# A fused decoder block on one core: first input and packed constants from ScalarE's queue, one transfer a row of maxima, early register loads and a new order

## The chip, the core and the metric

One Trainium2 chip, one core. The metric is the device time of one execution in microseconds (us), the median of several; smaller is better. Engines are named as in the profile: PE is TensorE, DVE is VectorE, ACT is ScalarE, POOL is GpSimd, SP is SyncE.

## The reference

Three post-norm sublayers on x (8 batches of 256 rows, 256 columns). Cut to what matters:

```python
x = ln(x + attn(x))                    # 16 query heads, 4 key heads of 64, rotary, softmax
x = ln(x + xattn(ctx, x, mask))        # 4 heads; keys: 77 context rows and the 256 rows of x
x = ln(ffn_added(x))                   # 8 experts, top 2 of a gate, softmax of both logits

# attn: q, k = rope(x @ Wq), rope(x @ Wkv[:, :256]); v = x @ Wkv[:, 256:]
#       out = softmax(q k^T / 8) v @ Wo + bo
# xattn: z = layernorm(x) * ln_l_g + ln_l_b; c = layernorm(ctx) * ln_x_g + ln_x_b
#       q = rms(z Wq) * qn_g / 8; k = rms([c Wkv_k, z Wlkv_k]) * kn_g; v = [c Wkv_v, z Wlkv_v]
#       out = softmax(mask(q k^T)) v @ Wo + bo
# ffn:  w, sel = top_k(x @ gate_w.T, 2); w = softmax(w)
#       x + sum over both of w * (x @ expert_w[sel].T)
```

All in float32; the last line adds x inside the norm, as `_layernorm(x + ffn(x))`.

## The kernel before

The work is cut into named steps, one batch at a time, and each engine runs its own list of them. The table `ORDER` (line 70) gives the five lists by hand: `3.a_max:2:1/E` is batch 3, step a_max, group 2, head 1, into PSUM bank E. There is no scheduler: an engine runs its list front to back, and semaphores (`done[step]`) hold a step until what it reads is there and what it overwrites has been read. `emptied_by` (line 349) names the step that frees a bank. Seven banks A to G go round, bank Y gathers the attention's output product.

Float32 products are made of three passes over a high and a low part (`split_product`, lines 701 to 703, and 802 to 804 for Wo). ACT writes the high part, DVE or POOL the low one: x_hi (a_xhi) and x_lo (a_xlo, POOL), w_hi (w_high) and w_lo (w_lo on DVE, w_plo on POOL). Weights come in 14 loads through 4 staging slots (w_load on SP).

A batch has three stages. Stage a is self-attention: a_proj (12 products of 256 columns for each of K, V, 0 to 3), a_rope on DVE and a_rot on POOL (rotary), a_turn (PE transposes), a_hi on ACT and a_lo on DVE; then per group a_max (a first product whose row maxima DVE takes, a_mx), a_mrow (PE turns the maxima to 8 rows), a_neg (ACT), a_row (SP copies them with DMA into one partition of t2), a_scores, a_exp (ACT), a_pv, a_div (DVE), a_ot, a_wo. At the end a_res, a_st (statistics), a_rs (POOL), a_norm give x1. Stage b is cross-attention with the same parts: b_ln takes the statistics of x1, b_zrs (POOL) the root, b_z (DVE) the normalised z, b_zt turns it; b_chi waits for the gains and for b_ct; b_row is the row of maxima. Stage c is the router: c_gate, c_route (ranks by comparing all pairs of 8 logits, DVE), c_exp, c_w, c_count and c_pos (places). Stages of neighbouring batches are interleaved.

Batches 0 to 5 scatter their rows by expert into DRAM (c_scat on POOL, into xs). s_edge gives the ends of the eight regions, s_pad (SP) writes one tile of padding behind each, with its row number loaded into a register of SP. Then 16 pairs of tiles go through s_get (SP), s_turn (PE), s_hi, s_lo, s_mm (PE, the expert's column read with a register), s_ev, s_put; s_took (POOL) gathers the results, s_sum, s_st, s_y, s_out finish a batch. Batches 6 and 7 run all 8 experts densely (c_expert, c_acc, c_st, c_y, c_out). s_back brings the kept x2 in.

The register load of s_mm stands inside its loop over both tiles:

```python
def s_mm(b, i):
    pe.wait_ge(done["s_lo"], nth("s_lo", b, i))
    o = take(("s_mm", b, i))
    for j in range(2):
        col = nc.tensor.value_load(col_of[0:1, 2 * i + j:2 * i + j + 1], min_val=0, max_val=(E - 1) * D)
```

## Time and profile before

| what | value |
|---|---|
| median of 3 runs | 649.93 us (648.71 to 654.71) |
| the profiled execution | 650.21 us |
| its span, first to last instruction | 648.4 us |
| mean granted clock of TensorE | 0.975 of full speed |
| busy: PE, DVE, ACT, POOL | 596.8, 517.0, 361.2, 232.9 us |
| instructions | 13392 |

The span is what the trace shows; the time is measured around it. The clock has two levels, 2.4 GHz (1.00) and 1.2 GHz (0.50); a stretch's value is their mean. Busy time counts a product until its result is out, though the next one starts earlier. "issue" in the chain of waits is time in which the engine waited for nothing that the profile shows.

### The profile page before, as it was taken

The page shows a single profiled execution, that of the slowest core. Times are in us where ns is not written, and L with a number is a line of the kernel's source. Part 1 is how long each engine was busy: PE and PEld are TensorE (multiplying, and loading weights), DVE is VectorE, ACT ScalarE, POOL GpSimd, SP SyncE. Part 2 cuts the span into 40 slices and gives each one's busy share as a digit, 9 for nine tenths or more (in the row PEclk, how much of TensorE's full clock was granted, in tenths as well). Part 3 has the DMA queues.
Part 4 walks back from the last instruction along what each step waited for, and adds up shares of the span by engine and source line. Part 5 has one row for each costly group of instructions (what it writes and reads, how often), then busy time and mean ns, then how long its engine had stood idle before and what let it go on. Part 6 is the DMA issues. An engine that isn't in the chain of part 4 may idle for free.

```text
span 648.4 us, 13392 instructions
## 1 busy us (share of the span) xinstructions
PE 596.8 (92%) x4688; PEld 565.5 (87%) x4688; DVE 517.0 (80%) x1278; ACT 361.2 (56%) x694; POOL 232.9 (36%) x225
## 2 busy tenths in 40 slices
...
DMA packets 32769, 33.54 MB, mean 52 GB/s; under 512 B 7256, under 2 KB 29184, under 8 KB 32704
## 3 DMA queue, kind: packets, MB, share of 16 engines
...
q14 instruction: 26, 0.21, 0.1%
...
## 4 chain that ended last, share of the span: by engine, by line
PE 75%; DVE 12%; issue 5%; ACT 3%; POOL 2%; SPq 2%; DMA 1%; POOLq 0%; DVEq 0%; ACTq 0%
PE bank_B L779 3%; PE bank_Y L802 2%; PE bank_A L779 2%; PE bank_Y L804 2%; PE bank_C L779 2%; PE bank_Y L803 2%; PE bank_G L779 2%; DVE mx L1396 2%; PE bank_D L779 2%; PE bank_B L910 2%; PE bank_E L779 2%; PE bank_A L701 1%; ACT t L1049 1%; PE bank_F L779 1%; POOL prob L1293 1%
## 5 line engine op out<-in xcount | busy, mean ns | idle before, releaser
L1227 POOL TENSOR_TENSOR rot_c<-rot_c,rot_s 128x512 f32<-128x512 f32 x40 | 52.8, 1320 | 108.6 <-DVE rot_s L1379 107.9
L802 PE MATMUL bank_Y<-w_hi,att_hi 128*128 128x256 f32 x128 | 37.6, 293 | 0.0
L1273 POOL TENSOR_TENSOR ri<-ss,half_neg 128x8 f32<-128x8 f32 x16 | 26.1, 1645 | 27.8 <-DVE ss L1461 27.6
L803 PE MATMUL bank_Y<-w_lo,att_hi 128*128 128x256 f32 x128 | 35.8, 280 | 0.0
L804 PE MATMUL bank_Y<-w_hi,att_lo 128*128 128x256 f32 x128 | 35.8, 280 | 0.0
L1293 POOL DMA_INDIRECT prob<-ys,row_at x24 | 23.6, 982 | 29.9 <-DMA ys<-rot_s 21.5
L779 PEld LDWEIGHTS bank_B<-val,prob 128*128 128x128 f32 x224 | 26.3, 192 | 1.2 <-ACT prob L1064 1.0
L779 PE MATMUL bank_B<-val,prob 128*128 128x65 f32 x224 | 27.0, 274 | 0.0
L1248 POOL TENSOR_TENSOR rs_a<-ve_a,half_neg 128x2 f32<-128x2 f32 x8 | 5.7, 716 | 59.2 <-DVE ve_a L1352 59.2
L802 PEld LDWEIGHTS bank_Y<-w_hi,att_hi 128*128 128x128 f32 x128 | 24.1, 188 | 0.2
L803 PEld LDWEIGHTS bank_Y<-w_lo,att_hi 128*128 128x128 f32 x128 | 24.2, 189 | 0.0
L701 PE MATMUL bank_A<-w_hi,x_hi 128*128 128x256 f32 (+1 forms) x44 | 14.4, 328 | 10.5 <-POOL x_lo L1222 9.9
L804 PEld LDWEIGHTS bank_Y<-w_hi,att_lo 128*128 128x128 f32 x128 | 24.1, 188 | 0.0
L1290 POOL DMA_INDIRECT xs<-x,row_at x12 | 11.8, 985 | 28.7 <-DVE row_at L1610 25.9
L1211 POOL TENSOR_TENSOR w_lo<-arena,w_hi 128x1024 fp32r<-128x1024 f32 (+1 forms) x9 | 19.5, 2179 | 7.2 <-ACT w_hi L1008 7.1
L779 PE MATMUL bank_G<-val,prob 128*128 128x65 f32 x176 | 21.0, 272 | 0.0
L779 PEld LDWEIGHTS bank_G<-val,prob 128*128 128x128 f32 x176 | 20.5, 192 | 0.0
L1049 ACT ACTIVATE t<-bank_G 64x512 fp32r<-64x512 f32 x28 | 16.5, 591 | 5.8 <-PE bank_G L716 5.6
L701 PEld LDWEIGHTS bank_A<-w_hi,x_hi 128*128 128x128 f32 x44 | 9.6, 219 | 11.2 <-issue 11.2
L1049 ACT ACTIVATE t<-bank_B 64x512 fp32r<-64x512 f32 x28 | 16.6, 592 | 4.3 <-PE bank_B L716 3.8
L1049 ACT ACTIVATE t<-bank_C 64x512 fp32r<-64x512 f32 x28 | 16.6, 592 | 3.5 <-PE bank_C L716 3.1
L1064 ACT ACTIVATE prob<-bank_D 128x512 f32<-128x512 f32 x20 | 12.0, 600 | 10.4 <-PE bank_D L767 10.3
...
## 6 DMA issues: line engine op xcount, KB each, us to landing
...
t<-mrow SPq DMA_DIRECT2D x64, 2.0 KB
```

Source lines behind the costliest of these rows:

```text
L701: mm(o, l_hi, r_hi, start=start, stop=False)
L779: ins_ = mm(o[:, c:c + VW], prob[p][:, jt, h * N + it * P:h * N + (it + 1) * P], val[:, jt, g, :], start=(jt == 0), stop=(jt == NT - 1))
L802: mm(o, l_hi, r_hi, start=(g == 0 and it == 0 and p == 0), stop=False, skip_group_check=True)
L803: mm(o, l_hi, r_lo, start=False, stop=False, skip_group_check=True)
L804: ins_ = mm(o, l_lo, r_hi, start=False, stop=(g == HKV - 1 and p == 1), skip_group_check=True)
L910: ins_ = mm(o[:, c:c + VW], probx[0:m, jt, h * N + it * P:h * N + (it + 1) * P], valx[0:m, jt, 2 * p + h, :], start=(jt == 0), stop=(jt == ...
L1049: ins_ = run(dst[:, heads, :], src, ACT.Copy)
L1211: ins_ = tt(dst(w_lo), staged, dst(w_hi), ALU.subtract)
L1227: tt(rot[n % 2], rot[n % 2], rot_s[n % 2][:].rearrange("p t h d -> p (t h) d"), ALU.add).then_inc(done["a_rot"], 1)
L1273: tt(ri[n][:], ss[n][:], half_neg[:], ALU.pow).then_inc(done["b_ri"], 1)
L1293: return nc.gpsimd.indirect_dma_start(dst, None, rows, bass.IndirectOffsetOnAxis(ap=at, axis=0))
L1396: v.tensor_reduce(mx[g % 2][:, :, h], o[:, :].rearrange("p (t n) -> p t n", t=NT), AX.X, ALU.max).then_inc(done["a_mx"], 1)
```

## The change

1. The first x_t (a_first), the constants (consts) and the gains (gains) are issued by ACT. Three constant transfers become one (by_row: identity, cos, sin), 13 gains and three s_consts become two (same, broadcast to all partitions, and columns); only tri stays on SP.
2. a_row and b_row copy both tiles' maxima in one transfer: mx is laid out head by tile, and the row is [1, 8, 128].
3. s_turn loads both column numbers of its pair of tiles into registers; s_mm uses them.
4. s_pad becomes eight steps, so that others can stand between them.
5. b_ln goes: a_st computes ve["z"] from the variance of a's statistics, and b_z normalises x_n, not x1. a_ldn and s_back:1 wait for b_z in return.
6. c_route is cut in two: c_top (sum, two v.max, difference, for c_exp) and the ranks, which c_count and, in batches 6 and 7, c_w wait for.
7. All five lists of `ORDER` are new.

```diff
-            def a_row(b, g):
-                row = t2[g % 2][DH:DH + 1, :, :].bitcast(F32).rearrange("o h (t n) -> o t h n", t=NT)
-                for it in range(NT):
-                    sp.dma_start(row[:, it, :, :], mrow[it * G:(it + 1) * G, :].bitcast(F32)).then_inc(row_in[g % 2], 16)
+                row = t2[g % 2][DH:DH + 1, :, :].bitcast(F32).rearrange("o h (t n) -> o (h t) n", t=NT)
+                sp.dma_start(row, mrow[:, :].bitcast(F32)).then_inc(row_in[g % 2], 16)
...
+            def a_first(b):
+                nc.scalar.dma_start(x_t[:], ins["x_t"][b].rearrange("(k p) n -> p k n", p=P)).then_inc(done["a_first"], 16)
+            def consts(b):
+                nc.scalar.dma_start(by_row[:], ins["by_row"]).then_inc(c_in, 16)
+            def gains(b):
+                nc.scalar.dma_start(same[:], ins["same"].partition_broadcast(P)).then_inc(g_in, 16)
+                nc.scalar.dma_start(columns[:], ins["columns"]).then_inc(g_in, 16)
...
-            def s_pad(b):
+            def s_pad(b, e):
                 sp.wait_ge(done["s_edge"], 1)
...
             def s_turn(b, i):
...
+                column[i] = [nc.tensor.value_load(col_of[0:1, n:n + 1], min_val=0, max_val=(E - 1) * D)
+                             for n in (2 * i, 2 * i + 1)]
...
             def a_st(b):
-                stats("a", tiles_of(x_n), P, NT).then_inc(done["a_st"], 1)
+                stats("a", tiles_of(x_n), P, NT)
+                v.tensor_scalar(ve["z"][:], mv["a"][:, :, 1], 1.0 + LN_EPS, LN_EPS * LN_EPS, ALU.mult,
+                                ALU.add).then_inc(done["a_st"], 1)
-            def b_ln(b):
-                dve.wait_ge(done["a_norm"], nth("a_norm", b))
-                stats("z", tiles_of(x1), P, NT).then_inc(done["b_ln"], 1)
...
+            def c_top(b):
+                o = filled("c_gate", b)
+                link(v.tensor_reduce(lg[:], o[:, 0:NT * 2 * E].rearrange("p (t s e) -> p t e s", t=NT, s=2), AX.X, ALU.add))
+                for it in range(NT):
+                    ins_ = v.max(by_size[:, it, :], lg[:, it, :])
+                link(ins_)
+                v.tensor_tensor(top[:, 2, :], by_size[:, :, 1], by_size[:, :, 0], ALU.subtract).then_inc(done["c_top"], 1)
```

Of the new lists one line of DVE at the end of the kernel stands for many; b_res of batch 7 was behind 1.s_y:

```diff
-        0.s_sum 7.b_div:0 0.s_st 6.c_acc:5 6.c_acc:6 1.s_sum 7.b_div:1 0.s_y 1.s_st 7.b_otlo 6.c_acc:7 6.c_st 1.s_y
-        7.b_res 6.c_y 7.b_st 2.s_sum 7.b_x2 2.s_st 7.c_lo 3.s_sum 7.c_route 2.s_y 7.c_w 3.s_st 7.c_acc:0 7.c_acc:1
+        0.s_y 7.b_div:1 1.s_st 6.c_acc:6 7.b_otlo 6.c_acc:7 6.c_st 7.b_res 1.s_y 7.b_st 2.s_sum 7.b_x2 2.s_st 6.c_y
```

ACT at the start of the program, before (cf and c_hi are b_chi, w_hi a weight split):

```order
L1008 ACT_TABLE_LOAD
L1008 ACTIVATE w_hi<-arena 128x2x256
L1027 ACTIVATE x_hi<-x_t 128x512
L1008 ACTIVATE w_hi<-arena 128x2x512
L1008 ACTIVATE w_hi<-arena 128x2x256
L1090 ACTIVATE cf<-bank_B,lc_b,lc_g 128x77
L1091 ACTIVATE cf<-bank_B,lc_b,lc_g 64x77
L1093 ACTIVATE c_hi<-cf 128x77
L1094 ACTIVATE c_hi<-cf 64x77
```

And after (by_row holds the identity, cos and sin, same and columns the gains):

```order
L999 DMA by_row<-by_row_dram 128x384
L996 DMA x_t<-x_t_dram 128x2x256
L1002 DMA same<-same_dram 128x704
L1003 DMA columns<-columns_dram 128x11
L1029 ACT_TABLE_LOAD
L1029 ACTIVATE x_hi<-x_t 128x512
L1008 ACTIVATE w_hi<-arena 128x2x256
L1008 ACTIVATE w_hi<-arena 128x2x512
```

Four transfers stand in front of the table load, and x_hi is ahead of the first weight split.

SP at the last padding writes and batch 7's last row of maxima (L659 a_row, L618 and L619 s_get), before:

```order
L604 TENSOR_LOAD pad_at
L604 ISA x2
L605 ISA
L605 DMA xs<-bo 128x256
L659 DMA t_1<-mrow 1x4x128 x2
L618 TENSOR_LOAD row_of
L618 ISA x2
```

And after (L588 and L589 are s_pad, L644 is a_row):

```order
L588 TENSOR_LOAD pad_at
L588 ISA x2
L589 ISA
L589 DMA xs<-same 128x256
L644 DMA t_1<-mrow 1x8x128
L588 TENSOR_LOAD pad_at
L588 ISA x2
L589 ISA
```

The row, now one transfer, has moved ahead of the last three of the eight padding writes.

PE at the first s_mm, before (L972 is s_turn, L716 another transpose, L865 b_max, L979 the register load, L701 to L703 the products of s_mm):

```order
L972 MATMUL bank_A<-ident,k_0 128x128 x4
L716 MATMUL bank_G<-ident,att 128x128 x4
L865 MATMUL bank_B<-k1x,t1x 128x256 x2
L865 MATMUL bank_D<-k1x,t1x 128x256 x2
L979 TENSOR_LOAD col_of
L979 ISA x2
L701 ISA
L701 MATMUL bank_F<-w_hi,k_0 128x256
L702 REGISTER_ALU
L702 MATMUL bank_F<-w_lo,k_0 128x256
L703 MATMUL bank_F<-w_hi,k_0 128x256
```

And after, at the second s_turn (L958) with its loads (L961); L849 is b_max, L685 to L687 the first s_mm:

```order
L958 MATMUL bank_A<-by_row,k_0 128x128 x4
L961 TENSOR_LOAD col_of
L961 ISA x2
L961 TENSOR_LOAD col_of
L961 ISA x2
L849 MATMUL bank_F<-k1x,t1x 128x256 x2
L849 MATMUL bank_C<-k1x,t1x 128x256 x2
L849 MATMUL bank_B<-k1x,t1x 128x256 x2
L685 ISA
L685 MATMUL bank_E<-w_hi,k_0 128x256
L686 REGISTER_ALU
L686 MATMUL bank_E<-w_lo,k_0 128x256
```

Both loads of a pair of tiles follow its transposes, and none stands in front of the products.

## Rows read from the trace of the kernel before

**Rows 1.** The page: the chain that ended last, by engine.

```profile
PE 75%; DVE 12%; issue 5%; ACT 3%; POOL 2%; SPq 2%; DMA 1%; POOLq 0%; DVEq 0%; ACTq 0%
```

**Rows 2.** Stretches: us, busy time of PE, PEld, DVE, ACT, POOL, PEclk, DMA share, GB/s.

```profile
5.00:10.00 5.00, 0.12 (x1) 0.15 (x1) 2.92 (x8) 2.01 (x3) 3.30 (x5) 1.00 0.80 251
10.00:15.00 5.00, 5.00 (x26) 5.00 (x27) 2.94 (x5) 0.19 (x1) 0.68 (x1) 1.00 0.38 53
...
320.00:360.00 40.00, 40.00 (x323) 38.27 (x322) 36.44 (x83) 25.47 (x51) 12.54 (x13) 1.00 0.06 17
...
500.00:520.00 20.00, 15.33 (x105) 14.22 (x105) 13.35 (x38) 7.07 (x13) 3.74 (x4) 0.83 0.32 106
...
610.00:620.00 10.00, 2.79 (x16) 2.18 (x16) 8.67 (x29) 0.01 (x1) 5.32 (x6) 0.77 0.52 158
```

**Rows 3.** Timeline of the start: start us, us, what [idle before <-releaser].

```profile
0.74 0.46 SPq L570 DMA_DIRECT2D arena<-kv_dram  x1
...
2.58 0.37 SPq L646 DMA_DIRECT2D x_t<-x_t_dram  x1
3.68 0.63 ACT L1008 ACTIVATE w_hi<-arena 128x512 fp32r<-128x512 f32 x1 [1.66 <-DMA arena<-kv_dram]
...
7.23 0.63 ACT L1027 ACTIVATE x_hi<-x_t 128x512 fp32r<-128x512 f32 x1 [2.92 <-DMA x_t<-x_t_dram]
...
7.63 0.87 POOL L1248 TENSOR_TENSOR rs_c<-ve_c,half_neg 77x1 f32<-77x1 f32 x1 [1.32 <-DVE ve_c L1352]
...
9.88 0.55 PE L701 MATMUL bank_A<-w_hi,x_hi 128*128 128x256 f32 x1 [9.88 <-POOL x_lo L1222]
```

**Rows 4.** The start: ScalarE in the timeline, then the chain of waits.

```profile
15.02 0.42 ACT L1090 ACTIVATE cf<-bank_B,lc_b,lc_g 128x77 f32<-128x77 f32 x1 [4.83 <-DMA g_k<-g_k_dram]
...
12.13 2.87 DMA g_k<-g_k_dram
...
32.92 0.47 PE bank_C L766
```

**Rows 5.** The stall: L605, SP, and the chain from 506 to 592 us.

```profile
L605 SPq DMA_DIRECT2D xs<-bo x8: 332/332/387, 500.7 to 508.5; - x8
...
508.92 1.30 SPq L659 DMA_DIRECT2D t<-mrow  x2
...
by line: issue 13.2%; PE bank_C L910 6.4%; PE bank_F L701 3.7%; PE bank_B L701 3.6%; PE bank_A L701 3.4%; PE bank_G L701 2.8%; PE bank_C L701 2.8%; PE bank_A L779 2.3%; PE bank_E L701 2.3%; PE bank_F L702 2.2%; PE bank_F L703 2.2%; PE bank_
...
506.66 4.67 issue
```

**Rows 6.** PE's timeline in an s_mm, and its register loads by line.

```profile
585.02 0.39 PE L701 MATMUL bank_D<-w_hi,x_hi 128*128 x1 [0.28 <-issue]
...
585.72 0.28 PE L703 MATMUL bank_D<-w_hi,x_lo 128*128 x1
586.14 0.39 PE L701 MATMUL bank_D<-w_hi,x_hi 128*128 x1
...
L979 PEldq TENSOR_LOAD <-col_of x32: 296/302/605, 522.5 to 585.4; - x32
```

**Rows 7.** The statistics of x1 on DVE, grouped.

```profile
L1346 DVE BATCH_NORM_STATS2 st_z<-x x16: 403/412/428, 84.1 to 534.3; 128x6 f32<-128x256 f32 x16
...
L1350 DVE BATCH_NORM_AGGREGATE mv_z<-st_z x16: 148/166/184, 84.9 to 534.9; 128x2 f32<-128x6 f32 x16
```

**Rows 8.** Timeline at 613 to 619 us.

```profile
613.18 0.74 DVE L1356 TENSOR_SCALAR x_n<-x_n,mv_s,rs_s 128x256 f32<-128x256 f32 x2 [0.79 <-POOL rs_s L1248]
...
618.78 0.47 PE L716 MATMUL bank_A<-ident,x 128*128 128x128 f32 x1 [6.97 <-DVE x L1356]
```

**Rows 9.** PE's timeline at 77 to 82 us.

```profile
77.44 0.50 PE L749 MATMUL bank_A<-k,t 128*128 128x256 f32 x2 [0.77 <-ACT t L1049]
...
81.12 0.42 PE L703 MATMUL bank_A<-w_hi,x_lo 128*128 128x256 f32 x1
81.33 0.41 PE L701 MATMUL bank_A<-w_hi,x_hi 128*128 128x256 f32 x1
```

More of the change, by code:

```diff
@@ L108 @@
-        3.a_scores:0:0:0/F 3.a_scores:0:0:1/A 3.a_scores:0:1:0/G 3.a_scores:0:1:1/C 1.b_pv:1/E 3.a_turn:2/B
-        3.a_pv:0:0/F 2.b_ct/A 3.a_pv:0:1/G 3.a_mrow:1/C 3.a_max:2:0/E 3.a_max:2:1/D 1.b_ot/F 3.a_max:2:2/A
-        3.a_max:2:3/C 2.b_cproj/B 3.a_scores:1:0:0/G 3.a_scores:1:0:1/E 3.a_ot:0/D 1.b_wo/A 3.a_scores:1:1:0/C
-        2.b_zt/F 3.a_pv:1:0/G 3.a_scores:1:1:1/E 3.a_mrow:2/D 0.c_count/A 3.a_turn:3/C 4.a_turn:K/B 3.a_pv:1:1/F
-        3.a_wo:0 3.a_max:3:0/G 3.a_max:3:1/E 2.b_cturn/D 2.b_proj:q/A 3.a_max:3:2/F 2.b_proj:k/C 3.a_scores:2:0:0/G
@@ new lines @@
+        1.b_ot/E 3.a_max:2:1/G 3.a_scores:1:0:0/D 3.a_scores:1:0:1/A 3.a_max:2:2/F 3.a_scores:1:1:0/C 3.a_max:2:3/D
+        3.a_scores:1:1:1/B 3.a_ot:0/A 3.a_turn:3/G 3.a_pv:1:0/F 3.a_mrow:2/C 2.b_cproj/E 4.a_turn:K/B 3.a_max:3:0/D
+        3.a_max:3:1/A 3.a_max:3:2/F 1.b_wo/C 3.a_max:3:3/G 2.b_zt/D 3.a_wo:0 3.a_pv:1:1/A 2.b_cturn/F 2.b_proj:q/G
+        2.b_proj:k/D 3.a_scores:2:0:0/B 3.a_scores:2:0:1/E 3.a_ot:1/C 3.a_scores:2:1:0/A 2.b_proj:v/F 3.a_mrow:3/B
+        3.a_scores:2:1:1/E 3.a_pv:2:0/A 2.b_turn:q/C 3.a_wo:1 2.b_turn:k/G 3.a_pv:2:1/F 2.b_maxc:0/B 2.b_maxc:1/E
@@ new lines @@
+        4.a_scores:0:0:0/G 4.a_scores:0:0:1/A 2.b_scores:1:0/B 2.b_scores:1:1/D 4.a_scores:0:1:0/G 2.b_scores:1:2/A
+        4.a_scores:0:1:1/B 4.a_pv:0:0/D 4.a_mrow:1/C 4.a_turn:2/G 2.b_pv:1/E 4.a_pv:0:1/A 4.a_max:2:0/B 1.c_count/C
+        4.a_scores:1:0:0/D 4.a_max:2:1/F 2.b_ot/G 4.a_max:2:2/E 4.a_scores:1:0:1/A 4.a_scores:1:1:0/B
+        4.a_scores:1:1:1/D 4.a_max:2:3/F 4.a_ot:0/A 4.a_turn:3/B 4.a_pv:1:0/C 5.a_turn:K/D 4.a_wo:0 4.a_max:3:0/G
+        2.b_wo/E 3.b_ct/F 4.a_mrow:2/A 4.a_pv:1:1/C 3.b_zt/B 4.a_max:3:1/G 4.a_max:3:2/D 3.b_cproj/F 4.a_max:3:3/A
@@ new lines @@
+        5.a_scores:1:0:1/F 3.b_ot/A 5.a_scores:1:1:0/B 5.a_scores:1:1:1/C 5.a_max:2:3/E 5.a_turn:3/D 6.a_turn:K/F
+        3.b_wo/G 5.a_pv:1:0/B 4.b_cproj/A 4.b_zt/C 5.a_wo:0 5.a_pv:1:1/E 5.a_mrow:2/G 5.a_max:3:0/B 5.a_max:3:1/D
+        5.a_max:3:2/F 5.a_max:3:3/C 4.b_proj:q/G 4.b_cturn/E 4.b_proj:k/B 5.a_scores:2:0:0/D 5.a_scores:2:0:1/A
+        5.a_mrow:3/F 5.a_ot:1/C 5.a_scores:2:1:0/D 5.a_pv:2:0/E 4.b_turn:q/A 5.a_scores:2:1:1/G 4.b_proj:v/D 5.a_wo:1
+        3.c_x2t/F 4.b_maxc:0/C 4.b_turn:k/E 5.a_pv:2:1/B 3.c_gate/G 2.c_count/D 5.a_scores:3:0:0/A 5.a_scores:3:0:1/F
```

615 lines of the change are left out of this document (298 added, 317 removed).

## The prediction

> **What bounds the kernel now.** I read the page's shares first, then the stretches, then the chain of waits and the timeline where the stretches show a loss. The chain of work that ended last lies 75% on TensorE (PE) and 12% on DVE [rows 1]. The stretches say where this average is made: from 320 to 360 us PE is busy 40.00 of 40 us at the full granted clock (2.4 GHz), and so it is through most of the middle. It is not in the first 40 us, in 500 to 520 (15.33 of 20, granted clock 0.83) and after 610 us (2.79 of 10, clock 0.77) [rows 2]. So the middle is worth little and the two ends and the stall at 506 us are worth reading. "A busy PE" also hides short gaps: a 128x256 product is listed with 0.28 us, but the next one starts 0.12 us later [rows 6], so a gap of less than 0.16 us leaves no idle time in the table.
>
> The profiled execution took 650.21 us for a span of 648.4 us, 1.8 us outside it, and stands 0.3 us over the median of 649.93. I make the sum against 650.2 and take the 0.3 off at the end. A measurement of this kernel can tell about 1% (6.5 us) from no change.
>
> **The start up to the first product.** PE idles 9.9 us and is released by x_lo [rows 3]. Before, x_t is SP's fifth transfer, issued at 2.58 us, and x_hi can read it at 7.23: 4.65 us. POOL then stands at rs_c (7.63 to 8.50), which the changed order puts behind x_lo. Now x_t is the second transfer of ScalarE's queue. That queue's issue is not in this trace; I take SP's 0.45 us, so it goes out near 1.2 and lands at 1.2 + 4.65 = 5.85. x_hi then ends at 6.5, x_lo starts at once (POOL's fills end at 7.63 - 1.32 = 6.31), and the product follows 9.88 - 8.50 = 1.4 us behind its start, at 7.9. The first weights go the other way: they were issued at 0.74 and used at 3.68 (2.94 us) [rows 3]; they now stand behind three small transfers (2.1 us). At 2.94 us they are used at 5.0, at x_t's 4.65 at 6.8, and 0.63 for w_hi and about as much for w_lo make 8.1. I take a first product at 8.0 instead of 9.88: **-1.9 us**. Ends: 0 (more bytes in flight at once, both land late) and -3 (x_t lands in 2.94).
>
> **The start behind it.** Before, 13 small gain transfers follow each other on SP; the last is issued at 12.13 and takes 2.87 us, and ScalarE, idle for 4.83 us, waits for it with cf at 15.02. Behind cf stand val, a weight split and the first k, and on POOL c_lo and the rotation of group 0 [rows 4]. Now two transfers from ScalarE bring all of it before any product, so cf waits only for PE's transposes of the context, which stand behind the 12 products of a_proj:K. At 1.2 GHz these are 0.21 us apart [rows 9], 2.6 us; with the two transposes some 2.9: about 10.9 instead of 15.02, 4.1 us sooner, of which 1.9 is counted. SP also issues the fourth weight load, which stood behind the last gain at 12.1 us, right away. What is late next: ScalarE's queue of evictions and weight splits in front of the first row of maxima, then that row's transfer, up to the first scores at 32.92 [rows 4]. These stay. I take 3 of the 4.83 us: **-3 us**. Ends: 0 (POOL and ScalarE only wait elsewhere) and -5.
>
> A rule against this part: the Trainium skill ("DMA: Bandwidth & Descriptors", Issuing engines are not separate DMA queues) says that transfers issued from different engines run on the same 16 DMA engines and interleave, so that a second queue saves only issue time. In the trace the DMA share is 0.80 in 5 to 10 us but 0.38 in 10 to 15 [rows 2], while SP issues small transfers one by one; that issue time is what I count in the second term, and by the rule the first term would shrink to 0.
>
> **Stall at 506 us.** SP writes eight pads, each after a register load, from 500.66 at (508.5 - 500.7) / 7 = 1.11 us apart, and the row of maxima of batch 7's last group is issued only behind them, at 508.92 [rows 5]. PE is idle 4.67 us until 511.33 [rows 5], and the granted clock of the stretch is 0.83: part of it at 1.2 GHz [rows 2]. The new order has this row behind five pads: 3 x 1.11 = 3.3 us sooner, and one issue of 0.65 us instead of two (1.30). Also PE's order now has b_proj q, k and v of batch 6 between c_count and these scores: 36 products of 0.12 us [rows 6], 4.3 us, to fill the time. Against it, s_edge now stands behind the last a_mx of batch 7. I take -3.7 us of the 4.67 and 0.8 of the low clock (0.17 of 20 us = 3.4 us at most [rows 2]): **-4.5 us**. Ends: 0 and -8.
>
> **Registers loaded a step ahead.** Each s_mm loads two column numbers on PE's queue. Between its two halves the products start 0.42 us apart instead of 0.12, 0.30 us lost; before the first half PE idles 0.28, and with the 0.16 that a product's listed time hides it is 0.44 [rows 6]. Sixteen times both would be 11.8 us, but of the chain from 506 to 592 us (86 us) only 13.2% is issue, 11.4 us, of which 4.67 is the stall above: 6.7 us is the most that can go. The loads don't go away; both now stand in a row behind the four transposes of s_turn, without a wait in front. One load takes 0.30 us by its own row [rows 6], and with its register work 0.78 on SP (1.11 less 0.33 of issue [rows 5]). Two make 0.6 to 1.56 us, and the 0.44 us of transposes and what PE still has queued must cover them. If only 0.35 are covered, up to 1.2 x 16 = 19 us stand against 11.8: +7. I take **-2 us**, between ends of -6.7 and +7, since from s_turn:0 to s_mm:15 either order has 465 products, 29 for each pair of tiles, and the load no longer waits for s_lo.
>
> The Trainium skill ("DMA: Bandwidth & Descriptors", Latency and other measured facts) gives a tensor_load a floor of about 600 ns; two in a row would be 1.2 us, inside the 0.6 to 1.56; at that floor 11.8 us against 16 x (1.2 - 0.35) = 13.6 the term would be +1.8 rather than -2.
>
> **Less work on DVE.** The statistics of x1 go (b_ln): 16 x 0.412 + 16 x 0.166 = 9.2 us of DVE [rows 7]; the step that adds epsilon stays as one of the same kind. Routing goes from 13 operations to 4 + 5 or 8, about even. The two v.max are not in the trace; the nearest row of so few columns is the aggregate with 0.166 us, so 0.1 to 0.5 us each. All of that lies beside a PE at 40.00 of 40: **0**. The same holds for one row transfer less on 40 rows, 0.65 us of issue each. b_z also loses the wait for a_norm, b_ln and rs_z. a_ldn now waits for b_z too: behind it on SP stand a_row:2 or b_ldc; since b_z stands on DVE ahead of the four maxima that a_row:2 needs, nothing. The new order itself: little can be won where PE is at 40.00 of 40 (I allow 2), and up to 8 lost. I take 0.
>
> **The tail.** From 610 to 620 us DVE is busy 8.67 of 10 [rows 2]. PE's last product for batch 7's b_wo ends at 618.78 - 6.97 = 611.81. Its b_res stands on DVE behind x_n (1.s_y), which waits 0.79 us for POOL and ends at 613.92, 2.1 us later [rows 8]; the new order puts b_res first. That and the second row transfer give **-1.5 us**; ends 0 and -3.5. PE's 6.97 us of idle time and the low clock behind it mostly stay.
>
> **Sum.** -1.9 - 3 - 4.5 - 2 + 0 - 1.5 = -12.9 us. 650.2 - 12.9 = 637.3, and less 0.3 for the median: **637.0 us**, its own range 631 to 643.
>
> **Rivals.**
> *More comes off (627 us).* The register loads are hidden whole (-6.7 instead of -2) and the stall with its low clock goes (-8 instead of -4.5), and the start gives 2 more: 637 - 4.7 - 3.5 - 2 = 626.8. For it: 29 products for each pair of loads. Against: DVE fills the tail, and what MoE gives must pass through it.
> *Only issue time is saved (647 us).* x_t lands no sooner (0), the start behind gives 1 less (-2), the loads cost 2 (+2), the stall keeps 1 us more (-3.5): 650.2 - 2 - 3.5 + 2 + 0 = 646.7. For it: the DMA share of 0.80 in 5 to 10 us [rows 2]. This is where the first rule above leads.
> *The order makes new stalls (slower, 658 us).* The place is the handover in each of batches 1 to 7, where PE waits for DVE's maxima. One such place is in the trace at 76.3 to 83 us: PE idles 0.77 us at 77.44, waits again before 80, and at 81 it takes 0.21 us for a product instead of 0.12 [rows 9], about 3 us in all. b_zt now stands directly behind a_mrow:0 in batch 1, and b_z behind four a_mx on DVE, and the c steps moved too. Seven such places cost 21 us: 637.3 + 21 = 658. From the fifth on (12.9 / 3 = 4.3) nothing is won. Against: the order keeps seven banks in play as before and DVE has 9 us less to do.
> *The wait moves (650 us).* At 506 us the row is on time but PE then waits for s_pad and the gathers of s_get, and what the start gives is taken back by POOL's weight splits (w_plo) before a_wo.
>
> **How the numbers follow.** My forecast 0.50, 627 us 0.14, 647 us 0.19, 650 us 0.07, 658 us 0.10. Faster by over 1% (under 643.4) are the first two and a third of the 647 case: 0.70. Within 1%: 0.20. Slower by over 1%: 0.10. The range 628 to 652 leaves out the 658 case and the far half of the 627 one.
>
> **What would show it.** First product of PE near 8.0 us; cf near 11; first a_scores near 27.5 instead of 32.9; in 500 to 520 PE busy over 18 of 20 and no low clock; products of s_mm 0.12 us apart throughout, with the gaps now behind s_turn; PE at 39 or more of 40 in each stretch of the middle; DVE some 10 us less in the sum. I am wrong if ScalarE's DMA issue takes over 1 us, if idle time of PE stands behind each L961 load, or if the granted clock falls between 90 and 480 us.

## The result and the profile after

The changed kernel takes 646.57 us (median of 20, from 640.74 to 650.74), the kernel before 650.07 us (median of 20): 3.5 us or 0.54% less. The ratio of the fast executions alone, which leaves out the changed kernel's four slowest (650.43 to 650.74 us), is 0.9925, with a 95% interval of 0.9897 to 0.9953. So it is 0.5 to 0.8% faster, where 637.0 us, 2%, was forecast. The profiled execution took 644.29 us for a span of 642.5 us, 5.9 us less than the 650.21 and 648.4 us of before. Most of its executions lie in two groups, from 643 to 645.5 us and from 648.5 to 651 us, and on the chip of the first experiments nearly all were in the upper one (649.25 us, ratio 0.9979, 0.9950 to 1.0008); where the 6 us between the groups lie is found below.

The page, the chain that ended last, by engine, answers to [rows 1] and looks nearly the same:

```profile
PE 76%; DVE 12%; issue 4%; POOL 3%; DMA 3%; ACT 1%; SPq 0%; POOLq 0%; DVEq 0%; ACTq 0%
```

The stretches (columns as in [rows 2]) do not. The stretch from 500 to 520 us is better, 19.75 us of PE instead of 15.33. But from 380 to 420 us, where PE was at 40 of 40 before, 2.9 us of it are missing and the granted clock is 0.87:

```profile
5.00:10.00 5.00, 0.00 (x0) 0.00 (x0) 1.10 (x6) 1.26 (x2) 2.97 (x5) 1.00 0.86 315
10.00:15.00 5.00, 4.50 (x26) 4.43 (x27) 3.92 (x7) 2.74 (x7) 0.03 (x1) 1.00 0.98 320
...
380.00:420.00 40.00, 37.12 (x262) 35.26 (x261) 32.21 (x69) 17.56 (x36) 17.09 (x18) 0.87 0.11 33
480.00:500.00 20.00, 18.43 (x142) 16.53 (x141) 18.79 (x54) 11.19 (x24) 9.27 (x10) 0.96 0.17 57
500.00:520.00 20.00, 19.75 (x138) 17.99 (x137) 13.90 (x42) 10.72 (x22) 8.41 (x7) 0.87 0.32 105
```

The timeline around that stretch shows why. Start and duration in us, then engine, line and tiles, in square brackets the idle time before and its releaser:

```profile
389.99 0.96 POOL L1292 DMA_INDIRECT xs<-x,row_at  x1 [0.30 <-issue]
390.98 2.53 POOL L1229 TENSOR_TENSOR rot_c<-rot_c,rot_s 128x512 f32<-128x512 f32 x2
393.46 1.26 POOL L1224 TENSOR_TENSOR x_lo<-x_t,x_hi 128x512 fp32r<-128x512 f32 x1
...
391.12 3.64 DVE L1354 TENSOR_SCALAR ve_a<-mv_a 128x2 f32<-128x2 f32 x1
394.67 0.15 DVE L1428 TENSOR_SCALAR ve_z<-mv_a 128x2 f32<-128x2 f32 x1
394.74 1.38 DVE L1389 TENSOR_TENSOR t<-bank_F,t 64x512 fp32r<-64x512 f32 x2
...
396.26 4.07 PE L894 MATMUL bank_F<-arena 128*128 128x65 f32 x18 [2.80 <-DVE t L1389]
```

ve_a is an operation on two numbers per partition, and takes 3.64 us. It ends at 394.76 us, within 0.1 us of the end of x_lo on POOL (393.46 + 1.26 = 394.72). POOL works through two rotations and x_lo without a gap there, since the four scatters of batch 3 (from 386.15 us, the last one shown) kept it until 390.95 us and the rotations piled up behind them. a_lo (t) stands behind ve_a on DVE, PE waits for it 2.80 us, and the clock falls behind the gap: 0.13 of 40 us is 5.2 us more. Together that is 8.0 us.

To see where the rest lies, the two traces are laid side by side by work issued: each product is given the interval at which its form follows itself undisturbed (0.12 us for 256 columns, as in [rows 6]), which sums to 561 us in either kernel, and the times are compared at which the same part of the 561 us has been issued. The us of the first column are therefore work issued, not times of the timeline. The 561 us are an estimate that depends on the interval taken for each form; the differences hang on it by a few tenths of a us. Minus is for the changed kernel being ahead:

| part of PE's 561 us of work | changed minus before at its end | won (-) or lost in it | forecast |
|---|---|---|---|
| first product | +0.6 us | +0.6 | -1.9 |
| to 15 us (first scores) | -2.9 | -3.5 | -3 |
| to 60 us (handover to batch 1) | -4.1 | -1.2 | 0 |
| to 360 us | -3.6 | +0.5 | 0 |
| to 380 us (handover from batch 5) | +4.2 | +7.8 | none |
| to 440 us | +3.4 | -0.8 | 0 |
| to 470 us (c_count, row behind the pads) | +0.6 | -2.8 | -4.5 |
| to 530 us (the 16 pairs) | -4.7 | -5.3 | -2 |
| last product | -7.5 | -2.8 | |
| end | -5.9 | +1.6 | -1.5 for both |

### The profile page after: what moved, and what is told of

Read it like the earlier page. It is cut to its first block, busy times and chain, and to the rows that moved or that the text cites. A ratio compares the mean times of both kernels' runs of the same rounds, so it can differ in the third digit from the quotient of the medians.

```text
span 642.5 us, 13294 instructions
## 1 busy us (share of the span) xinstructions
PE 596.2 (93%) x4688; PEld 565.5 (88%) x4688; DVE 508.8 (79%) x1234; ACT 361.3 (56%) x694; POOL 233.4 (36%) x225
## 4 chain that ended last, share of the span: by engine, by line
PE 76%; DVE 12%; issue 4%; POOL 3%; DMA 3%; ACT 1%; SPq 0%; POOLq 0%; DVEq 0%; ACTq 0%
PE bank_C L763 3%; PE bank_B L763 3%; PE bank_F L763 2%; PE bank_Y L786 2%; PE bank_Y L787 2%; PE bank_Y L788 2%; PE bank_D L763 2%; PE bank_A L763 2%; POOL prob L1295 2%; PE bank_E L763 2%; PE bank_A L700 2%; DVE mx L1398 2%; PE bank_F L894 2%; PE bank_C L894 2%; DVE t L1389 2%
## 5 line engine op out<-in xcount | busy, mean ns | idle before, releaser
L1229 POOL TENSOR_TENSOR rot_c<-rot_c,rot_s 128x512 f32<-128x512 f32 x40 | 51.4, 1290 | 150.9 <-DVE rot_s L1381 150.2
L763 PE MATMUL bank_C<-val,prob 128*128 128x65 f32 x192 | 23.1, 273 | 0.0
L763 PEld LDWEIGHTS bank_C<-val,prob 128*128 128x128 f32 x192 | 22.5, 192 | 0.4 <-ACT prob L1066 0.3
L1250 POOL TENSOR_TENSOR rs_c<-ve_c,half_neg 77x1 f32<-77x1 f32 x8 | 4.7, 583 | 41.7 <-DVE ve_c L1354 41.7
L685 PE MATMUL bank_A<-w_hi,x_hi 128*128 128x256 f32 x32 | 9.8, 308 | 10.5 <-DVE w_lo L1343 10.5
L1066 ACT ACTIVATE prob<-bank_D 128x512 f32<-128x512 f32 x23 | 13.8, 601 | 9.7 <-PE bank_D L751 9.7
L1051 ACT ACTIVATE t<-bank_F 64x512 fp32r<-64x512 f32 x28 | 16.6, 593 | 4.6 <-PE bank_F L700 4.2
L763 PE MATMUL bank_E<-val,prob 128*128 128x65 f32 x144 | 18.9, 288 | 0.0
L763 PEld LDWEIGHTS bank_E<-val,prob 128*128 128x128 f32 x144 | 18.3, 207 | 0.4 <-ACT prob L1066 0.4
L1460 DVE TENSOR_REDUCE ss<-arena 128x8 f32<-128x512 f32 (+1 forms) x24 | 14.2, 590 | 5.7 <-ACT arena L1119 3.0
```

What stands on the lines that cost most here:

```text
L763: ins_ = mm(o[:, c:c + VW], prob[p][:, jt, h * N + it * P:h * N + (it + 1) * P], val[:, jt, g, :], start=(jt == 0), stop=(jt == NT - 1))
L1051: ins_ = run(dst[:, heads, :], src, ACT.Copy)
L1066: run(prob[p][:, jt, :], o[:, :], ACT.Exp, scale=SCALE).then_inc(done["a_exp"], 1)
L1229: tt(rot[n % 2], rot[n % 2], rot_s[n % 2][:].rearrange("p t h d -> p (t h) d"), ALU.add).then_inc(done["a_rot"], 1)
L1460: link(v.tensor_reduce(ss[n][0:rows, 0:cols], sq[n][0:rows, 0:cols * DH].rearrange("p (h d) -> p h d", d=DH), AX.X, ALU.add))
```

## The experiments

Each was timed in five rounds against the kernel before on its chip. Three kernels were run first on one chip together with the changed kernel itself.

**The changed kernel again** (no edit).

> The changed kernel as it is, to be set beside the three variants of this job. Both theories expect a ratio of 0.990 to 0.995 to the kernel before, a PE gap of about 3 us at 393 us in front of b_pv of batch 5, and a stretch of some 10 us at half the granted clock behind it. If the clock falls there without the gap, or doesn't fall in this execution although the gap is there, the link between both is loose.

Measured: 649.25 us (643.87 to 650.38), ratio 0.9979 (0.9950 to 1.0008). The gap of 2.80 us is there again, now from 400 to 403 us, with the low clock behind it. The profiled execution lost another 7 us that the first trace did not show. In the timelines of after_again, DVE's weight split w_lo (two pieces) and POOL's four, then PE:

```profile
32.21 4.07 DVE L1343 TENSOR_TENSOR w_lo<-arena,w_hi 128x512 fp32r<-128x512 f32 x2
...
28.61 7.63 POOL L1213 TENSOR_TENSOR w_lo<-arena,w_hi 128x1024 fp32r<-128x1024 f32 x4
...
36.93 0.38 PE L740 MATMUL bank_A<-by_row,mx 128*8 128x128 f32 x1 [2.34 <-DVE mx L1398]
```

and the stretches there and behind it:

```profile
30.00:40.00 10.00, 7.33 (x44) 6.55 (x42) 9.30 (x13) 6.08 (x16) 6.37 (x5) 0.81 0.31 94
40.00:60.00 20.00, 20.00 (x129) 17.79 (x129) 11.83 (x24) 13.61 (x25) 11.57 (x7) 0.84 0.24 79
```

And the same two of the changed kernel's first trace:

```profile
31.26 2.03 DVE L1343 TENSOR_TENSOR w_lo<-arena,w_hi 128x512 fp32r<-128x512 f32 x2
...
27.94 7.64 POOL L1213 TENSOR_TENSOR w_lo<-arena,w_hi 128x1024 fp32r<-128x1024 f32 x4
```

The split takes 4.07 us where it ends with POOL's row (28.61 + 7.63 = 36.24 us), and 2.03 where it gets in between POOL's pieces. A few tenths of a us decide it: in after_again POOL's row starts 0.67 us later than in the first trace (28.61 and 27.94) and DVE's split 0.95 us (32.21 and 31.26). Behind 4.07 us the last maximum comes late, PE waits 2.34 us, and the clock is 0.81 from 30 to 40 us and 0.84 from 40 to 60 us (0.19 of 10 us and 0.16 of 20 us are 5.1 us). Together that is the 7 us. The same holds in the traces of the three edits below that leave this split where it is: it takes 2.00 us in scatter_later (634.41 us, clock 1.00 from 30 to 60 us), and 4.06 and 4.05 us in reduce_not_scalar and weights_first, where PE then waits 2.37 and 2.21 us. These are the two groups of times.

**Scatters later.**

```diff
-        2.c_scat 6.a_rot:0 3.c_scat 6.a_rot:1 6.a_rot:2 7.a_xlo 5.a_rs 5.b_zrs 6.a_rot:3
+        2.c_scat 6.a_rot:0 6.a_rot:1 6.a_rot:2 7.a_xlo 5.a_rs 5.b_zrs 6.a_rot:3 3.c_scat
```

> The four scatters of batch 3 (5 us of POOL from 386 us) stand behind the rotation of batch 6's group 3 instead of between the first two, nothing else moves. Theory (DVE's small operation ve_a is held up for 3.6 us by POOL's pile of two rotations and x_lo, PE runs dry for 2.8 us and the clock halves for 10 us): ve_a takes 0.17 us again, the gap at 393 us goes, no low clock between 380 and 420 us, and the time falls by 5 to 8 us against the changed kernel, to 636 to 639 us. Rival (the low clock in the middle comes by itself, whatever PE does): at most the 3 us of the gap go, and a low clock stays somewhere between 90 and 480 us.

Measured: 639.06 us (634.41 to 641.96), ratio 0.9842 (0.9802 to 0.9882), 10 us under after_again. In its timeline ve_a is short, and x_lo finds POOL idle; the stretch follows:

```profile
390.76 0.17 DVE L1354 TENSOR_SCALAR ve_a<-mv_a 128x2 f32<-128x2 f32 x1
...
391.00 1.28 POOL L1224 TENSOR_TENSOR x_lo<-x_t,x_hi 128x512 fp32r<-128x512 f32 x1 [0.89 <-ACT x_hi L1029]
```

```profile
380.00:420.00 40.00, 40.00 (x327) 38.14 (x326) 34.71 (x84) 23.60 (x48) 17.76 (x20) 1.00 0.10 33
```

The rival falls: the clock of this stretch is 1.00, so it was low for the gap's sake. One step moved on POOL is worth more than the whole change. Of the 10 us not all is this gap. Set against the changed kernel's first trace, which has the short split at 32 us as this one has, some 7.7 us are gained there, and another 1.6 us near 500 us, where the half clock lasts 3.4 us instead of 6.8. And after_again had 10 of 12 executions in the upper group. The spread of 7 us stays, as the split at 32 us is not touched.

**Reductions in place of tensor_scalar.**

```diff
+                if n == "a":
+                    return v.tensor_reduce(ve["a"][:], mv["a"][:, :, 1:3], AX.X, ALU.add)
...
-                v.tensor_scalar(ve["z"][:], mv["a"][:, :, 1], 1.0 + LN_EPS, LN_EPS * LN_EPS, ALU.mult,
-                                ALU.add).then_inc(done["a_st"], 1)
+                v.tensor_reduce(ve["z"][:], mv["a"][:, :, 1:4:2], AX.X, ALU.add).then_inc(done["a_st"], 1)
```

> All orders stay. The two small operations of a_st, tensor_scalar from SBUF to SBUF (variance plus epsilon), become tensor_reduce over the variance and a constant that lies beside it; for z the factor 1 + 1e-5 of the variance is left out. Theory (it is the form of the operation that has to wait for POOL, as every reduction in the trace takes its 0.68 us beside POOL's work too): ve_a ends within 0.3 us though POOL still works through its three operations, PE's gap at 393 us goes, and the time falls 5 to 8 us against the changed kernel. Rival (DVE was held up by its order, by a wait that the trace puts down to ve_a): ve_a or the operation behind it still ends with POOL's x_lo near 394.7, and the time stays within 1 us of the changed kernel.

Measured: 642.65 us (636.94 to 644.71), ratio 0.9882 (0.9839 to 0.9925), 6.6 us under after_again. DVE and POOL in its timeline:

```profile
397.52 0.16 DVE L1356 TENSOR_REDUCE ve_a<-mv_a 128x2 f32<-128x4 f32 x1
...
397.37 2.53 POOL L1230 TENSOR_TENSOR rot_c<-rot_c,rot_s 128x512 f32<-128x512 f32 x2
399.85 1.27 POOL L1225 TENSOR_TENSOR x_lo<-x_t,x_hi 128x512 fp32r<-128x512 f32 x1
```

Same order, same pile on POOL, and ve_a takes 0.16 us in the middle of it. So it is the form of the operation that waits, not DVE's place in the order. In the changed kernel's trace only two kinds are ever held: tensor_scalar from SBUF to SBUF, and tensor_tensor with both operands in SBUF. Those that read a PSUM bank (a_rope, a_lo, a_mx) and the statistics (0.41 us) keep their time beside POOL. DVE is held so some twenty times in this trace, and some fifteen times in that of the kernel before, and mostly it costs nothing: between 60 and 520 us PE has only two gaps over 0.8 us, and each stands behind such an operation. This agrees with the Trainium skill ("SBUF — State Buffer", Who interferes with whom): DVE and GpSimd share a second pair of ports as an exclusive lock; DVE takes it with two SBUF inputs (against a GpSimd instruction that reads SBUF) or in a two-port mode, which tensor_scalar can enter and a reduction on trn2 cannot, and the one that comes second waits for the whole of the other's instruction. Here ve_a waited for three of POOL's, not for one.

**First weights first.**

```diff
-        0.b_ldc 0.w_load:0 0.w_load:1
+        0.w_load:0 0.b_ldc 0.w_load:1
```

> On SP the first weight load stands ahead of the three transfers of context and masks (issued at 0.74 instead of 2.08 us), nothing else moves. Theory (the first product at 10.50 us waits for the weights, which landed near 9.0, 7 us behind their issue, and no longer for x_lo, which is there at 8.6): the weights land by 7 us, the first product starts at 8.7 to 9.2 us, and 1 to 2 us come off the whole, if the scores of batch 0 follow. Rival (all transfers of the first 10 us share the same bandwidth, x_t and the weights just change places): the first product stays at 10 us or more, and the time within 0.5 us of the changed kernel.

Measured: 645.07 us (643.54 to 651.11), ratio 0.9937 (0.9908 to 0.9967), which lies between the changed kernel's two groups; no gain can be told. The first product comes at 11.54 us, 1 us later than in the changed kernel. The weights were in time (w_hi ends at 6.4 us), but w_lo stands on DVE behind the context's statistics:

```profile
5.80 0.61 ACT L1008 ACTIVATE w_hi<-arena 128x512 fp32r<-128x512 f32 x1
...
10.81 0.68 DVE L1343 TENSOR_TENSOR w_lo<-arena,w_hi 128x512 fp32r<-128x512 f32 x1
```

Both theories missed this. It says that the start had to be moved as a whole, which a later run does.

Four more ran on a second chip.

**The split behind the maximum.**

```diff
-        0.a_mx:1:2 0.w_lo:8 0.a_mx:1:3 0.a_div:0:0 0.w_lo:9
+        0.a_mx:1:2 0.a_mx:1:3 0.a_div:0:0 0.w_lo:8 0.w_lo:9
...
-        0.w_gate 0.a_exp:0:1:1 0.w_high:9 0.a_neg:1 0.a_hi:2
+        0.a_exp:0:1:1 0.w_high:9 0.a_neg:1 0.a_hi:2 0.w_gate
```

> Changed kernel with one move near 32 us: DVE's weight split w_lo:8 stands behind the fourth row maximum of group 1 and the first a_div instead of ahead of them, and ScalarE's w_gate, which reads it, behind a_hi:2. Theory (the two pieces of w_lo:8 read two operands of SBUF and compete with four splits of POOL's in a row; in some executions they take 2.0 us, in others 4.1, PE then runs dry for 2.6 us at 34 us and the clock halves from 36 to 46 us): no gap over 1.2 us between 30 and 40 us, no low clock between 30 and 60 us in any execution, the slowest executions at 649 to 651 us go, and the median falls by 3 to 6 us against after_again (to 643 to 646 us), with the gap at 393 us still there. Rival (the low clock after 36 us is the chip's, not the gap's): it comes in some executions as before and the spread of 643 to 650 us stays.

Measured: 643.40 us (643.22 to 643.98, four executions), ratio 0.9905 (0.9887 to 0.9924). None of them lies in the upper group, and in the trace the clock is 1.00 from 30 to 60 us; the gap at 393 us is there, as said. Four executions are few, and the changed kernel itself did not run on this chip; but the next kernel has the same move, and its five executions lie within 0.7 us. That speaks against the rival.

**All three moves**, the two above and b_bias of batch 6 ahead of batch 4's scatters.

```diff
-        4.c_scat 6.b_bias 6.b_zlo
+        6.b_bias 4.c_scat 6.b_zlo
```

> The move of w_lo:8, the move of batch 3's scatters of the run before, and a third: b_bias of batch 6 ahead of batch 4's scatters on POOL, so that it no longer falls on DVE's c_top (1.45 us instead of 0.16 at 493 us). Theory: the gap of 1.96 us in front of c_count at 496 us shrinks under 1 us, the low clock behind it goes or shortens (2 to 4 us off), and with the other two the median is 632 to 636 us, with a spread under 4 us. Rival (the gap in front of c_count is the length of the chain of ranks itself): it stays over 1.5 us and the time is that of the moved scatters in their good executions, 635 to 638 us.

Measured: 633.78 us (633.23 to 633.97), ratio 0.9754 (0.9739 to 0.9769): faster than both kernels, 16 us under the one before, with a spread of 0.7 us. The subtraction of c_top, and PE at c_count, in the changed kernel, in this one, and this one's stretches:

```profile
493.31 1.45 DVE L1567 TENSOR_TENSOR top<-by_size 128x2 f32<-128x2 f32 x1
...
493.44 1.30 POOL L1233 TENSOR_TENSOR xr<-x,same 128x512 f32<-128x512 f32 x1
...
495.29 1.29 DVE L1576 TENSOR_TENSOR arena<-lg 128x128 f32<-128x128 f32 x1
...
498.18 0.18 PE L946 MATMUL bank_F<-chosen,tri 128*128 128x16 bf16 x1 [1.57 <-DVE chosen L1585]
```

```profile
485.65 0.16 DVE L1567 TENSOR_TENSOR top<-by_size 128x2 f32<-128x2 f32 x1
...
489.04 0.18 PE L946 MATMUL bank_F<-chosen,tri 128*128 128x16 bf16 x1 [0.41 <-DVE chosen L1585]
```

```profile
480.00:500.00 20.00, 19.02 (x152) 17.40 (x152) 18.58 (x64) 9.50 (x23) 13.34 (x14) 1.00 0.30 104
500.00:520.00 20.00, 18.36 (x150) 17.32 (x149) 14.89 (x30) 13.29 (x24) 2.23 (x2) 1.00 0.33 103
```

1.45 us become 0.16, the wait of 1.57 us becomes 0.41, and no low clock is left between 380 and 520 us. The move shortens more than c_top: the first operation of the ranks (L1576, with two SBUF inputs) took 1.29 us beside POOL's next operation and takes 0.28 us here, so both holds made the wait.

**Register loads back in s_mm**, on top of the three moves.

```diff
-                    col = column[i][j]
+                    col = nc.tensor.value_load(col_of[0:1, 2 * i + j:2 * i + j + 1], min_val=0, max_val=(E - 1) * D)
```

> The kernel of three_moves with both register loads back in s_mm, one ahead of each half. In the traces the gaps that hold the 32 loads lose 5.8 us in the kernel before and 4.4 to 5.4 in the changed one. Theory (the loads themselves were worth 0.4 to 1.4 us; the rest of what the pairs of tiles gained, 8.6 to 4.7 us of other gaps, came from the order): 0 to 1.5 us slower than three_moves. Rival (my term of -2, or -6.7 with the loads hidden whole): 2 us or more slower.

Measured: 640.14 us (639.22 to 640.87), ratio 0.9857 (0.9838 to 0.9876), 6.4 us slower than three_moves. The rival holds: in this order the hoisted loads are worth about as much as my lower end. (This trace is already 0.7 us behind that of three_moves before the first pair of tiles, so a little of the 6.4 us is not the loads'; the same holds for the 4.6 us of the next run.) Idle time stands in front of both halves again, and with the time hidden in the listed duration each loses 0.4 to 0.5 us:

```profile
535.05 0.38 PE L685 MATMUL bank_F<-w_hi,x_hi 128*128 x1 [0.31 <-issue]
...
536.26 0.38 PE L685 MATMUL bank_F<-w_hi,x_hi 128*128 x1 [0.24 <-issue]
```

**The row behind all pads**, on top of the three moves.

```diff
-        0.s_pad:4 7.a_row:3 0.s_pad:5 0.s_pad:6 0.s_pad:7
+        0.s_pad:4 0.s_pad:5 0.s_pad:6 0.s_pad:7 7.a_row:3
```

> The kernel of three_moves with batch 7's last row of maxima behind all eight padding writes instead of behind five, so 3.4 us later. In the changed kernel the row is there some 0.9 us before PE reaches the scores. Theory (the stall at 506 us was the row behind the pads, and the low clock hung on it): a gap of PE of 1.5 to 2.5 us in front of a_scores:3:0:0 near 502 us, a low clock behind it, 3 to 7 us slower than three_moves. Rival (PE's products of b_proj cover it, or what is lost comes back because s_get starts earlier): within 1 us of three_moves.

Measured: 638.37 us (637.48 to 640.89), ratio 0.9829 (0.9805 to 0.9852), 4.6 us slower. The stall is back, and larger than expected:

```profile
503.44 0.76 PE L749 MATMUL bank_E<-t,k 128*128 128x512 f32 x1 [4.10 <-issue]
```

The last four ran on a third chip, two of them from the kernel before.

**One load on each side of the transposes**, on top of the three moves.

```diff
+                first = load(2 * i)
                 for n in range(2 * KC):
...
-                column[i] = [nc.tensor.value_load(col_of[0:1, n:n + 1], min_val=0, max_val=(E - 1) * D)
-                             for n in (2 * i, 2 * i + 1)]
+                column[i] = [first, load(2 * i + 1)]
```

> The kernel of three_moves (633.8 us) with the two register loads of a pair on either side of s_turn's four transposes instead of both behind them. One load with its register work takes 0.64 us (532.36 to 533.00 us in the changed kernel's trace), two 1.27, and the transposes cover 0.44: 0.9 us of gap behind each s_turn. Theory (each load is covered by what PE still has queued in front of it, so one ahead of the transposes lies beside the step before): 0.3 us less for each of 16 pairs, 2 to 5 us off, 629 to 632 us. Rival (PE's queue is empty in front of s_turn, since that step waits for DMA and bank, so the first load only moves its gap): within 1 us of three_moves.

Measured: 635.06 us (632.98 to 637.92), ratio 0.9745 (0.9701 to 0.9789). Its interval holds that of three_moves, which did not run on this chip: no gain can be told.

**The start as a whole**, on top of the one before.

```diff
-        0.b_ldc 0.w_load:0 0.w_load:1 0.w_load:2 0.w_load:3 0.s_consts 0.a_ldn 0.w_load:4
+        0.w_load:0 0.b_ldc 0.w_load:1 0.w_load:2 0.w_load:3 0.w_load:4
...
-        0.b_cln 0.w_lo:0 0.b_cn
+        0.w_lo:0 0.b_cln 0.b_cn
```

> The kernel of one_load_each_side, and the start in another order: on SP the first weight load ahead of context and masks, x_n of batch 0 (256 KB, used at 18 us at the earliest) and tri behind weight load 8; on DVE w_lo:0 ahead of the context's statistics, behind which it waited until 10.8 us in weights_first; POOL's a_bias and ScalarE's s_tri later. Theory (in weights_first x_lo was there at 7.65 and w_hi at 6.4, only w_lo was late): first product at 7.5 to 8.3 us instead of 10.2, first scores 0.5 to 2 us earlier, and the time 0.5 to 2 us under one_load_each_side. Rival (what follows waits for the 512 KB weight loads anyway, and the context comes late): the first product is early but the first scores and the time stay within 0.5 us, or get worse.

Measured: 637.35 us (636.52 to 638.61), ratio 0.9784 (0.9743 to 0.9824), no faster than its base. PE in its timeline:

```profile
8.27 0.55 PE L685 MATMUL bank_A<-w_hi,x_hi 128*128 128x256 f32 x1 [8.27 <-POOL x_lo L1227]
...
12.17 0.36 PE L803 MATMUL bank_B<-by_row,ctx_n 77*128 77x77 f32 x1 [1.00 <-DVE ctx_n L1361]
14.35 0.58 PE L685 MATMUL bank_C<-w_hi,x_hi 128*128 128x256 f32 x1 [1.69 <-DVE w_lo L1346]
```

The first product is 2.2 us earlier than in the changed kernel, and nothing is won: PE then waits for the context and for the next weights. The first scores come at 33.34 us, 2.9 us later than in the kernel it was built on (30.45 us), so the rival's worse end is what happened.

**The kernel before with the loads behind s_turn.**

```diff
-                    col = nc.tensor.value_load(col_of[0:1, 2 * i + j:2 * i + j + 1], min_val=0, max_val=(E - 1) * D)
+                    col = column[i][j]
```

> The kernel before with the register loads alone moved from s_mm to behind s_turn. My prediction's term for this part was -2 us, with -6.7 and +7 as its ends. loads_back showed 6.4 us in the new order. Theory (the loads in s_mm cost 0.30 us between the halves and some in front of the first, whatever the order): 4 to 7 us faster than before. Rival (what hides them behind s_turn is the new order's 29 products for a pair): 0 to 2 us faster.

Measured: 649.55 us (646.52 to 655.06), ratio 0.9970 (0.9938 to 1.0002). In the old order the same edit gives 2 us by the ratio, 4 at most by its interval and 0.4 by the medians. Its trace shows where the rest went. The gaps in front of the halves are gone, but PE idles 1.42 us in front of 534.98 us and 0.82 us in front of 538.68 us, and then runs near half the granted clock where the kernel before has 1.00:

```profile
540.00:547.00 7.00, 7.00 (x37) 7.00 (x37) 0.60 (x2) 1.39 (x3) 0.00 (x0) 0.53 0.23 70
```

0.47 of 7 us is 3.3 us. The mean clock of its executions is 0.956 to 0.971, where most of the kernel before have 0.974 to 0.977.

**The kernel before with the row ahead of the pads.**

```diff
-        0.s_pad 7.a_row:3 0.s_get:0
+        7.a_row:3 0.s_pad 0.s_get:0
```

> The kernel before with batch 7's last row of maxima ahead of the eight padding writes instead of behind them. My term for the stall at 506 us was -4.5 us (3.7 of the gap and 0.8 of the low clock). Theory (row_behind_pads lost 4.6 us): PE's gap of 4.67 us at 506 us shrinks to under 1 us, the low clock from 509 to 515 us goes (3.4 us of it at most), and 4 to 7 us come off; some is given back where s_get waits for the padding writes, which end 1.3 us later. Rival (PE then waits for s_pad and s_get): under 2 us.

Measured: 651.33 us (650.59 to 653.06), ratio 1.0011 (0.9988 to 1.0035). The row goes out at 504.01 us instead of 508.92, the gap of 4.67 us [rows 5] is gone, and a larger one stands 14 us later, in front of s_turn:

```profile
504.01 1.20 SPq L659 DMA_DIRECT2D t<-mrow  x2
506.57 8.48 SPq L605 DMA_DIRECT2D xs<-bo  x8
517.24 6.57 SPq L619 DMA_DIRECT2D k<-xs  x6
...
520.51 1.12 PE L972 MATMUL bank_F<-ident,k 128*128 128x128 f32 x4 [7.46 <-DMA k<-xs]
```

In the old order the rival of the wait that moves, the prediction's 650 us, was right: 7.46 us for s_get, whose transfers wait for the pads.

## Why the prediction was wrong

The forecast was 637.0 us and the measurement 646.57, with the own range of 631 to 643 missed (the wide one of 628 to 652 holds it). What failed is first a term that was not in the sum, and then two that were.

**The new order in the middle, taken as 0.** This is the step that failed. I argued that little moves where PE is at 40 of 40, and for the slower rival I looked for waits on DVE's maxima in every handover. The runs showed another thing at another place: operations of DVE on SBUF alone, held up by a row of POOL operations. It happens at three spots that the new order made: ve_a at 391 us (7.8 us in the first trace, and the same gap in after_again; taking either the pile or the form away takes it away), w_lo:8 at 32 us (7 us, in part of the executions; split_behind_max has none), and c_top at 493 us (3.9 us from 440 to 460 us of PE's work, with its low clock). The price of the first alone turns 636.5 us into the 644.29 of the profiled execution. That 636.5 lies so near the forecast is luck: in the table the first product and the stall came out 4.2 us worse than forecast and the registers 3.3 us better, and parts that I had at 0 gave 1.5 us. The rival of 658 us had the right sign for the middle, but 3 us for each of seven handovers, where the runs show three places of 3.9 to 7.8 us with another cause.

The rival of 647 us (646.7) hit the number, and that is luck too. Its first term, 0 for the first product, was near (+0.6); but it had the loads cost 2 us, where that stretch gained 5.3, and it has nothing of the stalls that made the number. Two of my three signs of being wrong came: the granted clock fell between 90 and 480 us (0.87 from 380 to 420), and PE idles behind a pair of register loads (0.86 us). ScalarE's DMA issue took no more than 0.51 us.

**Less work on DVE, taken as 0.** The 9.2 us of statistics went as counted (DVE is busy 508.8 us instead of 517.0). But I took the step that adds epsilon as "one of the same kind", and so as worth nothing; usually it takes 0.17 us. The trace of before, grouped by line with least, median and greatest duration in ns, shows what the usual value hides:

```profile
L1352 DVE TENSOR_SCALAR ve_a<-mv_a x8: 169/170/170, 75.8 to 532.2; 128x2 f32<-128x2 f32 x8
L1352 DVE TENSOR_SCALAR ve_r<-mv_r x8: 169/170/1290, 155.6 to 616.2; 128x2 f32<-128x2 f32 x8
```

ve_r takes 0.17 us seven times and 1.29 once. The same row of the changed kernel has the 3.64 us in its greatest value, and its median has not moved:

```profile
L1354 DVE TENSOR_SCALAR ve_a<-mv_a x8: 168/168/3642, 73.5 to 532.3; 128x2 f32<-128x2 f32 x8
```

**First product, -1.9 us; measured +0.6.** x_lo came near the forecast: x_hi at 6.55 us against 5.85, x_lo ends at 8.59. The weights did not:

```profile
1.15 0.46 ACTq L996 DMA_DIRECT2D x_t<-x_t_dram  x1
...
2.08 0.39 SPq L574 DMA_DIRECT2D arena<-kv_dram  x1
...
6.55 0.63 ACT L1029 ACTIVATE x_hi<-x_t 128x512 fp32r<-128x512 f32 x1 [2.60 <-DMA x_t<-x_t_dram]
...
9.09 0.63 ACT L1008 ACTIVATE w_hi<-arena 128x512 fp32r<-128x512 f32 x1 [1.92 <-DMA arena<-kv_dram]
9.76 0.69 DVE L1343 TENSOR_TENSOR w_lo<-arena,w_hi 128x512 fp32r<-128x512 f32 x1 [2.83 <-ACT w_hi L1008]
...
10.50 0.58 PE L685 MATMUL bank_A<-w_hi,x_hi 128*128 128x256 f32 x1 [10.50 <-DVE w_lo L1343]
```

7.0 us from issue to use (2.08 to 9.09), where 2.94 to 4.65 were taken from rows of an emptier stretch; and from 5 to 10 us 315 GB/s are moved, with a DMA share of 0.98 behind it. That more transfers in flight made each later fits this, but no run shows it apart. The rule of the Trainium skill that I had set against this term ("DMA: Bandwidth & Descriptors", Issuing engines are not separate DMA queues) would have taken it to 0. This trace agrees: x_t was issued 1.43 us earlier than before, at 1.15 us, x_hi came only 0.68 us earlier, and the first product no earlier at all. start_and_one_load shows that even an early first product buys nothing here.

**The start behind it, -3 us; measured -3.5.** The size is right, but in part by luck. Some 1.7 us of it belong to no term of mine: the kernel before runs at half the granted clock for 3.4 us here, and the changed kernel at 1.00. Of before:

```profile
22.00:24.00 2.00, 2.00 (x11) 2.00 (x11) 0.67 (x2) 1.95 (x4) 0.82 (x1) 0.50 0.76 214
```

So the transfers of the gains and what hung on them gave 1.8 us rather than 3. cf starts at 13.81 us instead of the 10.9 that I had, as PE and with it the transposes of the context start late; the first scores come at 30.04 us instead of 27.5 (by my own terms 32.92 - 4.9 = 28.0). The handover to batch 1, where before had its other low clock (0.79 from 76 to 84 us, now 1.00), gave the 1.2 us behind it; I had it at 0.

**Stall at 506 us, -4.5 us; measured -2.8.** The row's part was right: in the new order it is worth 4.6 us (row_behind_pads), and before_row_first shows that this holds only where PE has other work until the gathers land: there the wait just moved, to 7.46 us in front of s_turn. What was missed is the next wait in front of it: c_count waited 1.57 us for the ranks, with c_top and then the first operation of the ranks held by POOL, and the low clock came anyway (0.87 from 500 to 520 us against 0.83). With the third move the wait is 0.41 us and the low clock is gone.

**Registers, -2 us; the stretch gained 5.3.** The mechanism was right and the size too small: 6.4 us in the new order (loads_back), near the end of -6.7. My fear that two loads in a row cost more than they save did not come true, nor did the +1.8 us that a load of 0.6 us gave: a load with its register work takes 0.64 us in this trace, and the stretch still gained; a gap of 0.86 us stands behind this s_turn (L958), but s_mm then runs through:

```profile
532.25 0.63 PE L958 MATMUL bank_B<-by_row,k 128*128 128x128 f32 x4
533.74 0.36 PE L878 MATMUL bank_A<-t1x,k1x 128*128 128x256 f32 x1 [0.86 <-DVE x_lo L1661]
```

In the old order the edit gives 4 us at most, as the gaps move and a low clock comes with them, so the loads and the order cannot be priced apart.

**The tail, -1.5 us; measured -1.2** (-2.8 on PE, 1.6 given back, as DVE and not PE sets the end).
